# A graph layer, attention and a router as one software pipeline: the first stage written out in full, reordered, and some of its work moved or merged

## The chip, the cores and the metric

The kernel runs on one core of a Trainium2 chip. A core has five engines, each with its own instruction stream: TensorE (PE, matrix products and transposes into eight banks of PSUM), VectorE (DVE), ScalarE (ACT), GpSimd (POOL) and SyncE (SP, which here only issues transfers). They are ordered against each other by semaphores. The metric is device time in microseconds of one execution, and lower is better.

## The reference, cut to what matters

8,192 tokens (128 graphs of 64 nodes) of 128 channels go through four residual layers. The change touches the first two.

```python
x = x + adj @ (layernorm(x) @ Wg) + bg                      # graph layer 0, per graph of 64 nodes
h = layernorm(x)
x = x + ffn(h)
# ffn(h):  a = rmsnorm(h, w_ln1); q, k, v = a@wq, a@wk, a@wv; rope on q and k; 4 heads, 2 kv heads
#          y = softmax(causal(q k^T / sqrt(32))) v          # per graph
#          f = h + y @ wo
#          flat = rmsnorm(f, w_ln2)
#          p = softmax(flat @ router); top 2 of 8 experts, renormalised
#          return f + sum over the two experts of p * swiglu_e(flat)
# then graph layer 1 with adj scaled by row sums:  d = (adj.sum(-1)+1e-5)**-0.5;  d[:,None]*adj*d[None,:]
# then a second mixture: 6 experts of three layers, top 2
```

Two facts of it are used by the change. The logits of the router are linear in f, which is h plus y @ wo, and the order of a token's logits does not depend on its scale. And h is the row-normalised x, so it is `hp` (the same x, scaled for the first rmsnorm as well) times one number per token.

## The kernel before, in words

There are three stages. **Stage one** (L148 to L1237) does graph layer 0, attention, the router, and the scatter of every token's row into the slots of its two experts. It works on 16 groups of 512 tokens, each as four tiles of 128. **Stage two** (from L1240) runs 71 blocks of 256 slots through an expert each. **Stage three** gathers the experts' rows, and does graph layer 1 and the second mixture.

Stage one is a software pipeline. An engine's `body` holds one call for each step of a group, each for a group of another age, so that one iteration moves six groups one step on (`DEEP` is 5). `sweep` writes eight iterations out, runs eight in a loop of the engine (`Fori`; POOL's loop and others of two parities hold two iterations in the body), and writes out the last five: 21 iterations. The order of the calls in a `body` is the order of work on that engine, and semaphore counts order the engines against each other. A step works as follows.

- The first layernorm: DVE statistics (L554, L562, L570), a power on POOL for 1/sqrt (`rs_a`, L343), ACT scales (`xn`, L402).
- Graph layer: PE takes row sums of the adjacency (`deg`, L901), `xn` times adjacency (L916), times the weight (L932); DVE adds to the stream (L589).
- The second layernorm: DVE (L597, L605), POOL (`rs_b`, L352), ACT writes it twice, `hp` (L420) and `f_all` (L427).
- Projections: PE transposes `hp` (L946); ACT writes its rounded half `hT_hi` (L436), DVE the rest `hT_lo` (L631). Each of q, the rotated q, k and the rotated k is three products in the rounded format fp32r (L952), v is twelve (L1022).
- Rope on DVE (L639, L678, L687), then scores on PE (L1061 for the mask, L1067 for 32 small products, shown as 64 rows), maximum and difference on DVE (L660, L668), exp on ACT, transposes on PE (L1090), `prTc` on ACT, the products with v on PE (`y`, L1118).
- DVE divides (`rden` L696, `yn` L706), PE transposes (L1135) and multiplies with wo (L1152), DVE adds `f_all` (f2, L719) and later adds the sum to the stream (base, L725).
- Router: ACT squares (L482), POOL's power (`rr`, L360), ACT scales `flat` (L492); PE transposes f2 (L1167), ACT copies (L500), PE forms logits (L1182); DVE takes the top eight (L746, L754), one-hots, ranks (with PE at L1197 to L1200), and the slot of each token. POOL then issues eight indirect transfers a group (`slots_in`, L371), which scatter `flat`.

At the end the counts of the experts give the table by which stage two runs (L878 to L886, L1237). In stage two POOL issues small loads (`weights`, L1515), one of them after every third block at first, and takes the power of the degrees (L1516).

Of the kernel before, what the change touches and what calls it, by code (L numbers as in the profile page):

```python
# [20 lines left out]
P = 128  # L21
# [75 lines left out]
def build(nc, x, adj_t, gnn0_w, gnn0_b, ln1, ln2, wqkv, wo, router0, w13, w2, gnn1_w, gnn1_b,  # L97
# [7 lines left out]
    slots_in = nc.dram_tensor("slots_in", (ROWS, C), f32, kind="Internal").ap()  # L105
    slots_out = nc.dram_tensor("slots_out", (NBLK * R, C), f32, kind="Internal").ap()
# [9 lines left out]
    with ExitStack() as whole:  # L116
# [14 lines left out]
        base_all = sb("base_all", [P, NG * TG, C])  # L131
# [5 lines left out]
        deg_all = sb("deg_all", [P, NG * TG])  # L137
# [10 lines left out]
        with ExitStack() as ctx:  # L148
            sb, sem = sb_in(ctx), sem_in(ctx)
            f_all = sb("f_all", [P, NG * TG, C])  # L150
            gw, gb, wo_sb = sb("gw", [P, C]), sb("gb", [P, C]), sb("wo_sb", [P, C])
            one_raw, one2, gb2 = sb("one_raw", [NN, P]), sb("one2", [NN, P], f32r), sb("gb2", [NN, P], f32r)
            rw = sb("rw", [P, NE0])
            rws = sb("rws", [P, NE0])
            wq_raw = sb("wq_raw", [P, 576])
            wq_hi, wq_lo = sb("wq_hi", [P, 576], f32r), sb("wq_lo", [P, 576], f32r)
            trib, oneb = sb("trib", [P, P], bf16), sb("oneb", [P, P], bf16)
            identb, maskb = sb("identb", [P, P], bf16), sb("maskb", [P, NN], bf16)
            xn, adjt, tT, hp = (sb(n, [P, TG, C]) for n in ("xn", "adjt", "tT", "hp"))

            hT_hi, hT_lo = sb("hT_hi", [P, GT], f32r), sb("hT_lo", [P, GT], f32r)
            q_cos, q_sin, k_cos, k_sin = (sb(n, [P, GT]) for n in ("q_cos", "q_sin", "k_cos", "k_sin"))
            q_rot, k_rot = sb("q_rot", [P, GT]), sb("k_rot", [P, GT])
# [3 lines left out]
            yn, yT, f2, f2T = (sb(n, [P, TG, C]) for n in ("yn", "yT", "f2", "f2T"))  # L167
            junk = sb("junk", [P, TG, C])
            st_a, mv_a, rs_a, nm_a = sb("st_a", [P, TG, 6]), sb("mv_a", [P, TG, 2]), sb("rs_a", [P, TG]), sb("nm_a", [P, TG])
            var_a, var_b, mhalf = sb("var_a", [P, TG]), sb("var_b", [P, 2, TG]), sb("mhalf", [P, 2, TG])  # L170
            st_b, mv_b = sb("st_b", [P, TG, 6]), sb("mv_b", [P, TG, 2])
            rs_b, nmr = sb("rs_b", [P, 2, TG]), sb("nmr", [P, 2, TG])
            mx = sb("mx", [P, NH, TG])
            rden = sb("rden", [P, TG, NH])
            ss, ssv, rr2 = sb("ss", [P, TG]), sb("ssv", [P, TG]), sb("rr2", [P, TG])
            lg, top, topi = sb("lg", [P, TG, 8]), sb("top", [P, TG, 8]), sb("topi", [P, TG, 8], u32)
            topf, oh = sb("topf", [P, TG, 2]), sb("oh", [P, TG, 2, 8])
            sel, carry, carry_b = sb("sel", [P, TG, 8], bf16), sb("carry", [P, 8]), sb("carry_b", [P, 8], bf16)
            carry_f, full = sb("carry_f", [P, 8], bf16), sb("full", [1, 8])
            selsum = sb("selsum", [P, 8])  # L180
            rank, ohr, slotf = sb("rank", [P, TG, 8]), sb("ohr", [P, TG, 2, 8]), sb("slotf", [P, TG * 2])
            cnti = sb("cnti", [P, 8], i32)
            spare, spare2 = sb("spare", [P, 8]), sb("spare2", [P, 1])


            ld_x, ld_adj, ld_w, ld_w2, ld_v, ld_cst = (sem(n) for n in ("ld_x", "ld_adj", "ld_w", "ld_w2", "ld_v", "ld_cst"))
            zeroed = sem("zeroed")

            dve_w, pool_w = sem("dve_w"), sem("pool_w")
            dve_t, pe_t = sem("dve_t"), sem("pe_t")  # L190

            B_DEG = 7
            B_GNNT = 7
            B_GNN = 5
            B_HT = 6
            B_V = 6
            B_PQ = 1
            B_PQS = 6
            B_PK = 2
            B_PKS = 5  # L200
            B_PRT = (3, 0)
            B_Y = (1, 4)
            B_YT = 0
            B_WO = 0
# [2280 lines left out]
```

## Time and profile before

| | us |
|---|---|
| median of 3 runs (lowest, highest) | 975.92 (974.93, 981.17) |
| the profiled execution's own time | 976.01 |
| its span in the profile | 974.2 |
| busy PE, DVE, ACT, POOL in the span | 877.7, 708.7, 553.1, 430.1 |

The profiled execution is within 0.1 us of the median, and 1.8 us longer than its span; that difference is the same before and after any change inside the program. "Busy" counts instructions at work on an engine; waiting, branches, register instructions and the issue of a transfer are not in it. Ends of matrix products are modelled, so a stretch of products is measured from start to start. The granted clock is that of TensorE, 1.00 being 2.4 GHz and 0.50 being 1.2 GHz.

### The profile page before, as it was taken

To read this page: it belongs to the slowest core of one execution; us is meant where nothing else is said; L and a number is where in the kernel's file an instruction comes from. 1 tells how busy PE (TensorE), PEld (TensorE's weight loads), DVE (VectorE), ACT (ScalarE), POOL (GpSimd) and SP (SyncE) were. 2 spreads that over 40 slices of the span, in tenths; PEclk is the share of its full clock that TensorE was granted. 3 is DMA by queue.
4 is the path that set the end of the run, shared out by engine and by line. 5 is a ranking of instruction groups with operands and counts; after the bars stand their busy time and mean duration, and the time that the engine had idled before them with its cause. 6 is when DMAs were issued, how large, how long until landed. Compare 5 with 4: busy or idle time off the path is not lost.

```text
span 974.2 us, 23631 instructions
## 1 busy us (share of the span) xinstructions
PE 877.7 (90%) x6722; PEld 699.5 (72%) x6723; DVE 708.7 (73%) x2864; ACT 553.1 (57%) x1167; POOL 430.1 (44%) x428
## 2 busy tenths in 40 slices
PE   8999888988866599999999989799999999999998
PEld 7787777877755599999999988455555555555554
DVE  5888768877843599777777778687767676767663
ACT  4787667776743356666566644455544454445454
POOL 3256656766744715240010030765555555545310
PEclk9999989999975699999999999999999999999999
DMA  4511111122100477666666651333333333333322
GB/s 129 151 46 56 44 43 59 51 62 93 32 28 25 133 194 207 162 183 175 161 176 163 177 144 54 111 109 107 104 103 109 106 129 112 118 108 112 100 87 88
DMA packets 102414, 105.95 MB, mean 109 GB/s; under 512 B 27102, under 2 KB 86384, under 8 KB 100176
## 3 DMA queue, kind: packets, MB, share of 16 engines
q1 hardware_dynamic: 91808, 86.36, 30.5%
q0 software_dynamic: 8880, 18.19, 6.1%
q10 hardware_dynamic: 1664, 0.66, 0.3%
q8 instruction: 29, 0.48, 0.2%
q14 instruction: 33, 0.27, 0.1%
HBM read 79.94 MB, written 25.23 MB: 108 GB/s over the span
## 4 chain that ended last, share of the span: by engine, by line
PE 39%; issue 12%; POOL 8%; DVE 4%; another core or an unknown queue 2%; ACT 1%; DMA 0%; POOLq 0%; DVEq 0%; ACTq 0%
PE banks L2220 15%; PE banks L2257 10%; POOL expert_rows L1542 5%; PE banks L2381 3%; PE banks L2373 3%; PE banks L2349 2%; PE banks L2232 2%; POOL xb_c L1552 1%; PE banks L2289 1%; POOL rs_c L1560 1%; DVE xn_c L1907 1%; PE banks L2278 0%; PE banks L2306 0%; DVE st_d L1924 0%
## 5 line engine op out<-in xcount | busy, mean ns | idle before, releaser
L1542 POOL DMA_INDIRECT expert_rows<-slots_out,slot_c x128 | 145.6, 1137 | 86.8 <-DVE ys L1777 55.0
L371 POOL DMA_INDIRECT slots_in<-flat,slot_now x120 | 120.2, 1001 | 39.1 <-issue 39.1
L2220 PE MATMUL banks<-xT_hi,w_hi 128*128 128x256 f32 (+1 forms) x426 | 126.3, 296 | 0.8 <-issue 0.6
L2220 PE MATMUL banks<-xT_hi,w_lo 128*128 128x256 f32 (+1 forms) x426 | 120.1, 282 | 0.0
L2220 PE MATMUL banks<-xT_lo,w_hi 128*128 128x256 f32 (+1 forms) x426 | 119.7, 281 | 0.0
L2257 PE MATMUL banks<-w_sb,prod 128*128 (+1 forms) x852 | 106.6, 274 | 2.1 <-DVE ys L1777 2.1
L2257 PEld LDWEIGHTS banks<-w_sb,prod 128*128 128x128 f32 (+1 forms) x852 | 101.0, 191 | 2.4 <-issue 2.3
L2220 PEld LDWEIGHTS banks<-xT_hi,w_hi 128*128 128x128 f32 (+1 forms) x426 | 75.6, 177 | 1.5 <-issue 1.5
L2220 PEld LDWEIGHTS banks<-xT_lo,w_hi 128*128 128x128 f32 (+1 forms) x426 | 75.9, 178 | 0.0
L2220 PEld LDWEIGHTS banks<-xT_hi,w_lo 128*128 128x128 f32 (+1 forms) x426 | 75.6, 177 | 0.0
L1600 ACT ACTIVATE w_hi<-w_raw 128x684 fp32r<-128x684 f32 x71 | 54.9, 773 | 30.8 <-PE banks L2220 24.2
L1567 POOL TENSOR_TENSOR rs_d<-var_d,mhalf 128x4 f32<-128x4 f32 x16 | 17.9, 1119 | 117.5 <-DVE var_d L1940 117.5
L1609 ACT ACTIVATE xT_hi<-banks,ln 128x256 fp32r<-128x256 f32 x71 | 33.7, 474 | 56.3 <-PE banks L2232 56.3
L2349 PE MATMUL banks<-f_hi,ew_hi 128*128 128x512 f32 x96 | 64.1, 668 | 1.4 <-ACT prod L1626 1.0
L1794 DVE TENSOR_TENSOR w_lo<-w_raw,w_hi 128x684 fp32r<-128x684 f32 x71 | 61.9, 871 | 0.0
L1633 ACT ACTIVATE flat<-banks,eb 128x512 f32<-128x512 f32 x64 | 43.8, 686 | 24.6 <-DVE ys L1968 13.0
L1615 ACT ACTIVATE act<-banks 128x512 f32<-128x512 f32 x71 | 42.6, 600 | 21.1 <-PE banks L2220 20.1
L1777 DVE COPY ys<-banks 128x256 f32<-128x256 f32 x71 | 30.5, 429 | 31.4 <-PE banks L2257 30.5
L1552 POOL TENSOR_TENSOR xb_c<-x,gb 128x512 f32<-128x512 f32 x16 | 20.5, 1284 | 71.5 <-DVE x L1868 71.2
L1803 DVE TENSOR_TENSOR prod<-banks,act 128x512 f32<-128x512 f32 x71 | 49.0, 690 | 1.0 <-remote 1.0
L1791 DVE SCALAR_TENSOR_TENSOR xT_lo<-banks,ln,xT_hi 128x256 fp32r<-128x256 f32 x71 | 34.2, 482 | 19.1 <-ACT xT_hi L1609 13.9
L2289 PEld LDWEIGHTS banks<-gw,tT_c 128*128 128x128 f32 x120 | 17.1, 219 | 34.4 <-ACT tT_c L1640 17.2
(312 smaller groups left out, 2438.5 us busy)
## 6 DMA issues: line engine op xcount, KB each, us to landing
gate_bc<-gates_dram SPq DMA_DIRECT2D x16, 1536.0 KB
w_raw<-in_w SPq DMA_DIRECT2D x71, 342.0 KB
xs<-slots_in SPq DMA_DIRECT2D x71, 128.0 KB
slots_out<-ys SPq DMA_DIRECT2D x71, 128.0 KB
base_all<-in_x SPq DMA_DIRECT2D x16, 256.0 KB
out<-ob SPq DMA_DIRECT2D x16, 256.0 KB, 2.6
slots_in<-zrow SPq DMA_DIRECT2D x20, 128.0 KB
adjt<-in_adj_t SPq DMA_DIRECT2D x32, 64.0 KB
```

The lines of the kernel that those rows point to most:

```text
L371: G.indirect_dma_start(out=slots_in, out_offset=bass.IndirectOffsetOnAxis(ap=slot_now0[p][:, n:n + 1], axis=0), in_=flat[p][:, n // 2, :], ...
L1542: G.indirect_dma_start(out=rows[p][:, n, :], out_offset=None, in_=slots_out[0:filled(g) * R, :], in_offset=bass.IndirectOffsetOnAxis(ap=sl ...
L1600: S.activation(w_hi[:, u % 2, :], w_raw[:, u, :], ACT.Copy).then_inc(w_hi_done, 1)
L1609: S.activation(xT_hi[:, u % 2, :], banks[0][:, 0:R], ACT.Copy, scale=ln[:, 1:2]).then_inc(hi_done, 1)
L1615: S.activation(act1[:, par, 0:2, :].rearrange("p c r -> p (c r)"), banks[1 + 3 * par][:, :], ACT.Silu).then_inc(silu_done, 1)
L1633: S.activation(h2[n % 3][:, :], banks[B_B[n]][:, :], ACT.Relu, bias=eb2[:, n:n + 1]).then_inc(per["rb"].sem, 1)
L1791: V.scalar_tensor_tensor(xT_lo[:, u % 2, :], banks[0][:, 0:R], ln[:, 1:2], xT_hi[:, u % 2, :].bitcast(f32), ALU.mult, ALU.subtract).then_i ...
L1794: V.tensor_tensor(w_lo[:, u % 2, :], w_raw[:, u, :], w_hi[:, u % 2, :].bitcast(f32), ALU.subtract).then_inc(w_lo_done, 1)
L1803: V.tensor_tensor(prod[:, par, 0:2, :].rearrange("p c r -> p (c r)"), banks[3 + 3 * par][:, :], act1[:, par, 0:2, :].rearrange("p c r -> p ...
L2220: last = T.matmul(banks[bank][0:m, half * R:(half + 1) * R], ww[:, par, n * HIDP + c * P:n * HIDP + c * P + m], xx[:, par, :], start=q == ...
L2257: last = T.matmul(banks[7][:, t * P:(t + 1) * P], prod[0:widths[c], par, c, t * P:(t + 1) * P], w2_sb[0:widths[c], bass.ds(e * (KC * C) + ...
L2349: last = T.matmul(banks[B_A[n]][:, :], ww[:, w], ff[p][:, :], start=q == 0, stop=q == 2)
```

## The change

Stage one is written anew; stages two and three change in a few lines.

- All iterations are written out, with waits on constants. `DEEP` is 7, so there are 23 iterations, and the order of calls is another on every engine.
- The first layernorm runs in seven batches (`LN`: group 0, group 1, groups 2 and 3, then four times three groups) at iterations 0 to 3 and 5 to 7, and x is loaded early.
- q, k and their rotations are one f32 product each, from one f32 copy `hT`; `hT_lo` goes. v is four f32 products of 72 columns: 64 of v and 8 of the router. Rope's four multiplications become two of 1,024 columns, and the two sums one.
- wo gets 8 more columns (wo times the router), so the logits are the sum of columns of v, scaled, and columns of wo. The transposes of f2, their copy and the logits' products go.
- `f_all` is no longer written by ACT: f2 is formed by four scalar-tensor-tensor operations from `hp`, the ratio of the two scales, and wo's bank.
- The sum base goes to POOL, as 16 additions at the start of stage two.
- The row sums of the adjacency are made once, at the end of stage one: 2 MB are loaded, eight products run in four calls, ACT copies, SP writes 32 KB to DRAM and reads it back, PE transposes in block 8 of stage two and DVE adds the constant there.
- `carry` is kept in a slice of `sel_all`; small memsets (`held`), the operation `spare2` ahead of the scatters, and one of two operations in `rden` and `yn` go; adjacency, the router's tiles and `hp` get more buffers.

```diff
-            DEEP = 5
-            EVEN = 8
+            LN = ((0,), (1,), (2, 3), (4, 5, 6), (7, 8, 9), (10, 11, 12), (13, 14, 15))
+            LN_AT = (0, 1, 2, 3, 5, 6, 7)
+            DEEP = 7
...
-                for i in range(EVEN):
-                    body([i - k if i >= k else None for k in range(DEEP + 1)])
-                with engine.Fori(EVEN, NG) as i:
-                    body([i - k for k in range(DEEP + 1)])
-                for i in range(NG, NG + DEEP):
-                    body([i - k if i - k < NG else None for k in range(DEEP + 1)])
+                for i in range(NG + DEEP):
+                    body([i - k if 0 <= i - k < NG else None for k in range(DEEP + 1)], [b for b in range(len(LN)) if LN_AT[b] == i])
...
+                            for t in range(TG):
+                                n = g * TG + t
+                                last = V.scalar_tensor_tensor(f2_all[:, n, :], hp[g % 4][:, t, :], ratio[:, n:n + 1], wo_out[:, t // 2, t % 2, 0:C], ALU.mult, ALU.add)
...
-                            dve.wait_ge(at["logits"], g + 1)
-                            V.tensor_tensor(lg[:, :, :], banks[B_LOGITS][:, 0:TG * NN].rearrange("p (t e) -> p t e", t=TG)[:, :, 0:8],
-                                            rr2[:, :].unsqueeze(2).broadcast_to([P, TG, 8]), ALU.mult).then_inc(router.sem, 1)
+                            dve.wait_ge(at["wo"], upto("wo", g + 1))
+                            dve.wait_ge(at["vl"], upto("vl", g + 1))
+                            V.tensor_tensor(lg[g % 2][:, :, :].rearrange("p (j t) e -> p j t e", j=2), wo_out[:, :, :, C:],
+                                            v_logits[g % 2][:, :, :].rearrange("p (j t) e -> p j t e", j=2), ALU.add).then_inc(at["lg"], 1)
...
-                        for q, (w, h) in enumerate(((wq_hi, hT_hi), (wq_hi, hT_lo), (wq_lo, hT_hi))):
-                            last = T.matmul(banks[bank][:, :], w[:, n * P:(n + 1) * P], h[:, 0:GT], start=q == 0, stop=q == 2)
-                        last.then_inc(done, 1)
+                        T.matmul(banks[bank][:, :], wq[:, n * P:(n + 1) * P], hT[:, :], start=True, stop=True).then_inc(done, 1)
...
+                        for g in range(NG):
+                            s = slice(g * TG, (g + 1) * TG)
+                            G.tensor_tensor(base_all[:, s, :], f2_all[:, s, :], base_all[:, s, :], ALU.add).then_inc(based, 1)
...
+                                pool.wait_ge(based, NG)
                                 pool.wait_ge(y_copied, due_block)
                             pool.dma_start(dst, src).then_inc(ld_w, 16)
+                        pool.wait_ge(degrees, 1)
                         G.tensor_tensor(deg_all[:, :], deg_all[:, :], mhalf[:, :], ALU.pow).then_inc(prepared, 1)
...
                             dve.wait_ge(prepared, 8)
+                            dve.wait_ge(based, NG)
                             add0(0, 0)
```

How the order moves is seen in three places, each in the middle of stage one. PE, from the ranks to the products with v, one iteration. Before:

```order
L1197 MATMUL banks<-sel,trib 128x32
L1198 MATMUL banks<-carry_b,oneb 128x32
L1200 MATMUL banks<-sel,oneb 128x24
L1200 MATMUL banks<-sel,oneb 128x16
L1200 MATMUL banks<-sel,oneb 128x8
L1135 MATMUL banks<-cst,yn 128x128 x4
L1061 MATMUL banks<-maskb,identb 128x256 x4
L1067 MATMUL banks<-k_rot,q_rot 64x64 x32
L946 MATMUL banks<-cst,hp 128x128 x4
L1152 MATMUL banks<-wo_sb,yT 128x128 x4
L901 MATMUL banks<-cst,adjt 128x64 x4
```

Now (L919 is y, L891 the scores, L928 the transposes of y, L831 the projections):

```order
L956 MATMUL banks<-sel_all,trib 128x32
L957 MATMUL banks<-sel_all,oneb 128x32
L959 MATMUL banks<-sel_all,oneb 128x24
L959 MATMUL banks<-sel_all,oneb 128x16
L959 MATMUL banks<-sel_all,oneb 128x8
L919 MATMUL banks<-v_diag,prT 64x66 x16
L885 MATMUL banks<-maskb,identb 128x256 x4
L891 MATMUL banks<-qk_rot 64x64 x32
L823 MATMUL banks<-cst,hp 128x128 x4
L928 MATMUL banks<-cst,yn 128x128 x4
```

y and the scores now follow the ranks directly, and the transposes of y stand three calls behind y instead of one behind the ranks; L901, L1167 and L1182 have no successor.

POOL, one iteration and the start of the next. Before (`rr` is the scale of `flat`, L371 a scatter):

```order
L370 TENSOR_TENSOR spare<-mhalf 128x1
L371 DMA slots_in<-flat,slot_now 69632x128 x3
L360 TENSOR_TENSOR rr<-ssv,mhalf 128x4
L371 DMA slots_in<-flat,slot_now 69632x128 x2
L352 TENSOR_TENSOR rs_b<-var_b,mhalf 128x8
L371 DMA slots_in<-flat,slot_now 69632x128 x3
L343 TENSOR_TENSOR rs_a<-var_a,mhalf 128x4
```

Now (L319 is `rr`, L314 `rs_b`, L329 a scatter):

```order
L314 TENSOR_TENSOR rs_b<-var_b,mhalf 128x8
L329 DMA slots_in<-flat,slot_now 69632x128 x5
L319 TENSOR_TENSOR rr<-ssv,mhalf 128x4
L329 DMA slots_in<-flat,slot_now 69632x128 x3
L314 TENSOR_TENSOR rs_b<-var_b,mhalf 128x8
L329 DMA slots_in<-flat,slot_now 69632x128 x5
```

`rs_a` and `spare` no longer stand between the scatters of two groups; the five in a row are one group's, and the three behind `rr` are the last two of it and the first of the next group.

DVE, around the wait for y. Before:

```order
L547 MEMSET spare 128x1
L554 BN_STATS st_a<-base_all 128x6 x4
L766 TENSOR_TENSOR oh<-topf,cst 128x64
L696 RECIPROCAL rden<-banks 128x8 x2
L784 CAST carry_b<-carry 128x8
L774 TENSOR_TENSOR sel<-oh 128x32
L706 TENSOR_TENSOR yn<-banks,rden 128x256 x2
L625 SCALAR_TENSOR_TENSOR nmr<-mv_b,rs_b 128x8
L547 MEMSET spare 128x1
L562 BN_AGGR mv_a<-st_a 128x2 x4
L805 TENSOR_TENSOR rank<-banks,cst 128x32
L789 TENSOR_REDUCE selsum<-sel 128x8
```

Now (L603 is `rden`, L611 `yn`, L706 to L713 the slots, L529 to L544 the second layernorm):

```order
L523 TENSOR_TENSOR base_all<-banks,base_all 128x512
L695 TENSOR_TENSOR rank<-banks,cst 128x32
L557 TENSOR_TENSOR ratio<-rs_b,inv_h 128x4
L529 BN_STATS st_b<-base_all 128x6 x4
L701 TENSOR_TENSOR ohr<-oh,rank 128x64
L603 RECIPROCAL rden<-banks 128x16
L706 TENSOR_REDUCE slots_f<-ohr 128x8
L536 BN_AGGR mv_b<-st_b 128x2 x4
L713 CAST slot_now<-slots_f 128x8
L611 TENSOR_TENSOR yn<-banks,rden 128x512
L543 TENSOR_SCALAR var_b<-mv_b 128x4
L544 TENSOR_SCALAR var_b<-mv_b 128x4
```

The slots of the older group and a part of the second layernorm stand between `rden` and `yn`, and statistics of the second layernorm fill the place ahead of `rden`, where before the first layernorm's stood.

## Rows read from the trace of the kernel before

**Rows 1.** Windows: stretch, length, busy (instructions) PE, PEld, DVE, ACT, POOL, clock, DMA, GB/s
```profile
164.06:251.55 87.49, 76.75 (x950) 66.29 (x950) 71.48 (x346) 65.06 (x175) 60.12 (x61) 0.96 0.21 65
251.55:308.79 57.24, 41.08 (x468) 34.08 (x467) 31.80 (x137) 29.02 (x81) 30.34 (x33) 0.76 0.10 31
338.45:600.00 261.55, 258.34 (x2223) 257.71 (x2224) 204.53 (x411) 153.34 (x276) 50.48 (x49) 0.99 0.63 168
600.00:974.00 374.00, 340.55 (x1347) 201.51 (x1345) 260.81 (x1296) 184.70 (x322) 182.43 (x172) 0.95 0.32 105
```

**Rows 2.** Timeline, DVE, L696: start, us, operation, [idle before <-releaser]
```profile
41.29 0.21 DVE L696 RECIPROCAL rden<-banks 128x8 f32<-128x8 f32 x1 [0.59 <-PE banks L1118]
...
88.62 0.21 DVE L696 RECIPROCAL rden<-banks 128x8 f32<-128x8 f32 x1 [1.71 <-remote]
...
108.35 0.21 DVE L696 RECIPROCAL rden<-banks 128x8 f32<-128x8 f32 x1 [4.14 <-remote]
...
164.06 0.28 DVE L696 RECIPROCAL rden<-banks 128x8 f32<-128x8 f32 x2 [1.71 <-remote]
...
308.79 0.21 DVE L696 RECIPROCAL rden<-banks 128x8 f32<-128x8 f32 x1 [4.26 <-PE banks L1118]
```

**Rows 3.** Groups of instructions, DVE, 164.06 to 251.55 (five groups of tokens)
```profile
L554 DVE BATCH_NORM_STATS2 st_a<-base_all 128x6 f32 x16 | 3.5, 274 | 0.0
...
L631 DVE TENSOR_TENSOR hT_lo<-banks,hT_hi 128x512 fp32r<-128x512 f32 x5 | 3.4, 685 | 0.4 <-ACT hT_hi L436 0.4
...
L696 DVE RECIPROCAL rden<-banks 128x8 f32<-128x8 f32 x11 | 1.6, 184 | 13.3 <-remote 10.9 <-PE banks L1118 2.4
```

**Rows 4.** Timeline, PE, one iteration of the loop
```profile
169.04 1.00 PE L901 MATMUL banks<-cst,adjt 128*128 128x64 f32 x8
...
172.14 0.60 PE L1167 MATMUL banks<-cst,f 128*128 128x128 f32 x4
...
172.50 0.48 PE L952 MATMUL banks<-hT_hi,wq_hi 128*128 128x512 f32 x1
...
173.98 1.00 PE L1182 MATMUL banks<-rws,f2T 128*128 128x64 f32 x8
```

**Rows 5.** Timeline, PE, f32 products of 512 columns in stage three
```profile
711.28 1.02 PE L2373 MATMUL banks<-h,ew 128*128 128x512 f32 x2
712.14 1.02 PE L2373 MATMUL banks<-act,ew 128*128 128x512 f32 x2
```

**Rows 6.** Timeline, POOL, first and last of one iteration's eight scatters
```profile
77.33 1.05 POOL L371 DMA_INDIRECT slots_in<-flat,slot_now  x1 [0.56 <-issue]
...
89.13 0.97 POOL L371 DMA_INDIRECT slots_in<-flat,slot_now  x1 [0.30 <-issue]
```

**Rows 7.** Timelines, PE and POOL, the stream of score products L1067 and a scatter
```profile
74.23 0.91 PE L1067 MATMUL banks<-k_rot,q_rot 32*64 32x64 f32 x64
...
267.98 0.56 PE L1067 MATMUL banks<-k_rot,q_rot 32*64 32x64 f32 x34
...
274.61 0.55 PE L1067 MATMUL banks<-k_rot,q_rot 32*64 32x64 f32 x12 [0.94 <-issue]
...
272.54 0.97 POOL L371 DMA_INDIRECT slots_in<-flat,slot_now  x1 [0.30 <-issue]
```

**Rows 8.** Timeline, SP, the first load of stage two
```profile
327.86 3.88 SPq L1431 DMA_DIRECT2D xs<-slots_in  x4
```

**Rows 9.** Timeline, POOL, loads that wait in stage two
```profile
354.97 0.56 POOL L1515 DMA_DIRECT2D gate_bc<-in_e_w  x1 [9.91 <-DVE ys L1777]
...
366.49 0.55 POOL L1515 DMA_DIRECT2D ew<-in_e_w  x1 [10.97 <-DVE ys L1777]
```

**Rows 10.** Page, costliest groups and DMA issues (KB each, us to landing)
```profile
L1552 POOL TENSOR_TENSOR xb_c<-x,gb 128x512 f32<-128x512 f32 x16 | 20.5, 1284 | 71.5 <-DVE x L1868 71.2
...
L1791 DVE SCALAR_TENSOR_TENSOR xT_lo<-banks,ln,xT_hi 128x256 fp32r<-128x256 f32 x71 | 34.2, 482 | 19.1 <-ACT xT_hi L1609 13.9
...
out<-ob SPq DMA_DIRECT2D x16, 256.0 KB, 2.6
```

More of the change, by code:

```diff
@@ L166, in build @@
             prT = sb("prT", [P, 2, TG, P])
[L167 to L179, printed above, removed]
@@ new lines, in build @@
+            var_b, rs_b = sb("var_b", [P, NG, 2, TG]), sb("rs_b", [P, NG, 2, TG])
+            nmr, inv_h, ratio = (sb(n, [P, NG * TG]) for n in ("nmr", "inv_h", "ratio"))
+            ss, ssv, rr2 = (sb(n, [P, NG * TG]) for n in ("ss", "ssv", "rr2"))
+            mx, rden = sb("mx", [P, NH, TG]), sb("rden", [P, TG, NH])
+            v_logits, lg, top, rank = ([sb(f"{n}{i}", [P, TG, 8]) for i in range(2)] for n in ("v_logits", "lg", "top", "rank"))
+            topi, topf = [sb(f"topi{i}", [P, TG, 8], u32) for i in range(2)], [sb(f"topf{i}", [P, TG, 2]) for i in range(2)]
@@ L421, in hp_, with hTc @@
                             last.then_inc(at["hp"], 1)
-                    def f_(g):
+                    def hTc(g):
                         if g is not None:
-                            act.wait_ge(at["nmr"], g + 1)
-                            for t in range(TG):
-                                last = S.activation(f_all[:, bass.ds(g * TG + t, 1), :].rearrange("p o c -> p (o c)"), stream(g, t), ACT.Identity,
-                                                    scale=rs_b[:, 0, t:t + 1], bias=nmr[:, 0, t:t + 1])
-                            last.then_inc(at["f"], 1)
@@ new lines, in deg_ @@
+                    def deg_(j0):
+                        if j0 == 0:
+                            pe.wait_ge(at["qks"], upto("qks", NG))
+                            pe.wait_ge(ld_adjn, 16)
+                        for j in range(j0, j0 + 2):
+                            last = T.matmul(banks[B_DEG][0:16, :], halves[:, 7 - j:23 - j], adjn[:, 8 * j:8 * j + 8, :].rearrange("p t n -> p (t n)"), start=j == 0, stop=j == 7)
+                        if j0 == 6:
+                            last.then_inc(at["deg"], 1)
@@ new lines, in body @@
+                    def body(g, new):
+                        if g[3] == 0:
+                            router_of_wo(1)
+                        pk(g[4])
+                        prT_(g[5])
+                        if g[5] == NG - 1:
+                            deg_(0)
+                        v(g[4])
+                        gnn(g[2])
+                        rank_(g[6])
+                        y(g[5])
+                        if g[5] == NG - 1:
+                            deg_(2)
+                        scores(g[4])
+                        hT_(g[3])
```

1128 lines of the change are left out of this document (461 added, 667 removed).

## The prediction

> **What bounds the kernel now.** I read the windows first [rows 1]. Stages two and three, from 338 us on, are PE's: it is busy 258 of 261.6 us and 341 of 374. The change leaves their products as they are, so what it is worth is decided ahead of that, in stage one. There no engine fills the time. Over five groups of the loop, 164.06 to 251.55, a group takes 17.5 us, in which PE is busy 15.35, DVE 14.30, ACT 13.0 and POOL 12.0 (each busy time of the row by five).
>
> Then the times at which DVE starts on y, one per group, as a clock of the pipeline [rows 2]: group 0 at 41.29, group 3 at 88.62, group 15 at 308.79. From group 3 to 15 are 12 groups in 220.2 us, 18.35 each. Three things make that more than the engines' work. The first pass of the loop ends at 108.35, 19.7 us after the start before it, with DVE idle for 4.1. In the loop DVE waits for y at nearly every group, 10.9 us in five groups by the releaser "remote", some 1.7 of it even where y's products are long issued [rows 2, 3]. And the last three groups take 57.2 us, 19.1 each [rows 1], with less work in flight.
>
> From y of group 15 to the first load of stage two, at 327.86, are 19.1 us [rows 2, 8]: transposes, wo, f2, the squares, the power, the top eight, ranks, counts.
>
> **The change, per group in the steady state.** PE loses the row sums, 1.00; the transposes of f2, 0.36 from start to start; and the logits' products, 1.00 [rows 4]. The twelve projections cost 2.96, twice the 1.48 us that six take from 172.50 to 173.98. In their place come four in f32. The nearest row is stage three's: two rows make one product, and such a pair takes 0.86 from start to start [rows 5], so four take 3.44, or 0.48 more. Twelve products of v become four wider ones, and wo's grow by 8 columns; I count both at zero, between a loss of about 0.1 (wo) and a gain of under 0.5 (v). PE: 15.35 - 1.00 - 0.36 - 1.00 + 0.48 = 13.5.
>
> One rule speaks against this edit. By the Trainium skill's "FP8 and Floating Point Precision", section "TensorE Precision Notes", a true FP32 product makes four passes where a rounded one makes one. As an estimate from that page, the projections would be 2.96 * 4/3 = 3.95 and PE 14.0; the pair's measured 0.86, against 0.74 for three rounded products, agrees in direction but gives 16 per cent, not a third.
>
> DVE loses `hT_lo`, 0.68, the base sum of the same shape, 0.68, and from group 7 on the first layernorm, of which the statistics alone are 3.5 us for 16, so 0.88 per group [rows 3]. f2 becomes four operations of 128 columns: the nearest row is one of 256 at 0.482 [rows 10], so f2 costs between what it did (0.68) and 1.93; I take 1.2, nearer the middle as these are half as wide, so +0.5. Fewer `rden`, `yn` and rope operations and memsets against new small ones are put at zero (they can only be a gain of some tenths). DVE: 14.30 - 0.68 - 0.68 - 0.88 + 0.5 = 12.6.
>
> POOL loses `rs_a` and the extra operation ahead of the scatters. What stays is eight scatters, `rr` and `rs_b`, which took 77.33 to 90.10 back to back [rows 6], with 0.3 to the next: 13.1. ACT loses four activations and one copy and stays far below.
>
> So three engines come out at 12.6, 13.1 and 13.5, and 13.5 is the floor. I do not take the floor. DVE's wait for a y already issued has nothing in the diff that removes it; 12.6 and 1.7 are 14.3, and with a few tenths for ranks 14.5. That also leaves POOL 1.4 us free per group, and PE 1.0. **I take 14.5**, between 13.5 and the 17.5 of now.
>
> **Start, drain and tail.** To group 0's y: less on PE, more statistics early, x loaded sooner; zero, within 3 us. Groups 0 to 3 took 47.3 us. The batches of three groups cost DVE two groups' statistics extra in each of three iterations, 1.8 us, about what `hT_lo` and the base sum give back; zero. Groups 3 to 12: nine at 14.5 = 130.5. The last three: less work is in flight, so 13 each, 39, if the stall described below does not come back; before they were 57.2. Group 15's y: 88.6 + 130.5 + 39 = 258.1 instead of 308.8, a gain of 50.7.
>
> The tail keeps its chain: f2, squares, power, top eight, ranks. The logits leave, but they ran beside the squares and the power, so nothing is won. New is the way of the row sums through DRAM: a copy, a write and a read, each transfer at about the 2.6 us of the nearest row [rows 10]. They start when wo of the last group is done, several us behind its y, and 0.6 + 2 * 2.6 fits into the rest of 19.1. Zero; if that cover is gone, up to 5 us.
>
> **Stage two.** The 16 additions on POOL are as large as the row of 1.284 [rows 10], 20.5 us together. They stand ahead of the small loads. POOL waits there 9.9, 11.0 and more us for expert blocks [rows 9], so the first load comes about 11 us late and the third on time; zero. If the first weights' lateness passes to the power and casts, it still has until stage three. The wait for row sums in block 8 falls into the same idle time.
>
> The profiled execution took 976.0, the median of the runs is 975.9. 976.0 - 50.7 = **925 us**.
>
> **Rivals.**
>
> *A, the floor holds.* If the wait for y goes with the new order (`rden` now stands later, behind statistics), PE's 13.5 sets the pace in all twelve groups but the last three at 12.5: 121.5 + 37.5 = 159, y of group 15 at 247.6, a gain of 61.2: 915. For it: DVE has other work to do before it asks. Against: three engines within 1 us rarely overlap that well.
>
> *B, the waits stay.* The freed time turns into waiting: PE, DVE and POOL wait for one another round the ring of ranks, slots, scatters and buffers, and only the loop's first passes and half the drain are won. 17 per group: 204, a gain of 16: 960. For it: now, too, a group takes 2 us more than its busiest engine.
>
> *C, slower.* The stream of score products, 64 rows, takes 0.91 us when POOL is not scattering (74.23). In the written-out drain it met scatters and took from 267.98 to 275.16, 7.2 us, with gaps that nothing in the profile releases; it ended about when the last scatter of that run (272.54 to 273.51) had been carried out [rows 7]. In the loop the two missed each other: POOL stood in its gap between two groups' scatters. The change shrinks that gap from some 4 us to 1.4. If every stream met scatters and paid 6.3 more, a group would take 20.8, twelve 250, and the kernel 1,005. It decides at 18.35 per group, a price of 3.9 each. Against it: scatter 0 of a group waits for the slots, which DVE makes only behind `rden`, and the scores follow y directly on PE, so they still fall into POOL's wait; and a late PE makes that wait longer, which shifts the pace towards 15 or 16 rather than 21.
>
> *D, a cover fails.* The row sums' way through DRAM or the additions show with 5 to 15 us: 930 to 940, inside the range.
>
> **Chances.** The forecast (915 to 940, with D) 0.55; A and better 0.13; B, or part of the stall of C (940 to 966) 0.18; nothing won 0.06; C or another loss 0.08. The range reaches from below A's 915, less the gain put at zero for v and small operations (0.5 for twelve groups, 6 us, and some start), to B less a little: 905 to 957. Within 1 per cent, about 10 us, this kernel's measurement cannot be told from no change. Faster by more than that 0.86, the same 0.06, slower 0.08.
>
> **What would show it.** In the changed profile the starts of `rden` (L603) should lie 14 to 15 us apart from group 3 to 12, and the last near 258; the first near 41. The idle time of DVE ahead of `rden` tells the forecast (1.5 to 2) from A (under 0.5). The score products (L891) in 0.9 us, or with gaps of "issue" beside a scatter, decide C. From the last `rden` to SP's first load of slots should be 19 us, and POOL's additions should end before its first wait for a third block. From the first block of stage two to the end nothing should move, some 636 us. It would be wrong if stage two itself grew, or if a buffer's wait that no row shows set the pace.

## The result: slower by 1.5 per cent, and the profile after

| | us |
|---|---|
| predicted (range) | 925 (905 to 957) |
| median after (lowest, highest of 10) | 992.34 (986.58, 996.95) |
| median before on the same chip (10) | 976.02 |
| ratio (95% interval) | 1.0153 (1.0117 to 1.0189) |
| profiled execution, its span | 996.93, 995.1 |

Ratios, here and below, leave out executions in a slower state that the chip shows at times, whatever the kernel.

The windows of the changed kernel answer to [rows 1]. Their columns are the stretch, its length, the busy time of PE, PEld, DVE, ACT, POOL, the granted clock, the DMA share and GB/s. The first line covers the groups from y(3) to y(12), the second the last three, the third one instruction in stage two.

```profile
91.95:238.77 146.82, 131.94 (x1492) 101.62 (x1492) 108.23 (x442) 94.98 (x260) 104.31 (x91) 0.92 0.18 54
238.77:302.76 63.99, 44.34 (x410) 28.84 (x391) 28.41 (x112) 22.35 (x64) 31.60 (x30) 0.71 0.08 27
333.58:352.77 19.19, 2.54 (x23) 2.35 (x21) 19.19 (x2) 2.07 (x5) 19.19 (x17) 0.67 0.13 40
```

The timeline of DVE at `rden`, which answers to [rows 2], gives the clock of the pipeline (start, us, operation):

```profile
43.40 0.24 DVE L603 RECIPROCAL rden<-banks 128x16 f32<-128x16 f32 x1
...
91.95 0.26 DVE L603 RECIPROCAL rden<-banks 128x16 f32<-128x16 f32 x1
...
238.77 0.24 DVE L603 RECIPROCAL rden<-banks 128x16 f32<-128x16 f32 x1
...
302.76 0.26 DVE L603 RECIPROCAL rden<-banks 128x16 f32<-128x16 f32 x1 [1.56 <-PE banks L919]
```

From group 3 to 12 a group takes 146.82 / 9 = 16.31 us: faster than before, but not the 14.5 of the forecast. The last three take 64.0, more than the 57.2 of before. Group 15's y comes 6.0 us earlier than in [rows 2], where 50.7 were forecast.

**Where stage one lost it.** One iteration's score products (L891) and what follows them on PE, with what the idle time ended on in brackets, and then POOL in the same microseconds (L329 is a scatter, L319 `rr`):

```profile
206.65 0.85 PE L891 MATMUL banks<-qk_rot 32*64 32x64 f32 x36
207.97 0.29 PE L891 MATMUL banks<-qk_rot 32*64 32x64 f32 x2 [0.47 <-issue]
208.73 0.25 PE L891 MATMUL banks<-qk_rot 32*64 32x64 f32 x1 [0.47 <-issue]
209.45 0.34 PE L891 MATMUL banks<-qk_rot 32*64 32x64 f32 x4 [0.48 <-issue]
210.23 0.52 PE L891 MATMUL banks<-qk_rot 32*64 32x64 f32 x21 [0.43 <-issue]
210.68 1.11 PE L823 MATMUL banks<-cst,hp 128*128 128x128 f32 x4
...
214.99 3.60 PE L831 MATMUL banks<-hT,wq 128*128 128x512 f32 x8
...
205.87 1.05 POOL L329 DMA_INDIRECT slots_in<-flat,slot_now  x1 [0.19 <-issue]
207.23 0.97 POOL L329 DMA_INDIRECT slots_in<-flat,slot_now  x1 [0.30 <-issue]
208.51 0.97 POOL L329 DMA_INDIRECT slots_in<-flat,slot_now  x1 [0.30 <-issue]
...
215.28 0.97 POOL L329 DMA_INDIRECT slots_in<-flat,slot_now  x1 [0.30 <-issue]
216.55 0.98 POOL L329 DMA_INDIRECT slots_in<-flat,slot_now  x1 [0.30 <-issue]
```

The 64 rows, 0.91 us in [rows 7] where POOL was idle, take 4.03 here, in pieces with gaps that nothing in the profile releases. The length goes by the scatters whose data moves meanwhile: of the nine streams from 91.93 on, four with two scatters took 2.4 to 2.6 us until the next product, four with three took 4.0 to 4.4, and one with five took 4.7. In four of the nine no load of instructions moved at all, so there at least the gaps are not such loads. The projections at 214.99 run beside scatters too, without a gap. Over the run, the page puts 20.8 us of idle time down to "issue" ahead of these products:

```profile
L891 PE MATMUL banks<-qk_rot 32*64 32x64 f32 x1024 | 32.7, 244 | 21.2 <-issue 20.8
```

The granted clock falls behind the longer of these stalls. It was 1.00 from 193.49 to 206.65, 0.98 in the stall, and 0.51 (the 1.2 GHz level) in the 3.4 us after it, where L823 takes 1.11 us and 0.66 in the iteration before. Behind each of the five streams of 4 us or more it was 0.50 to 0.63 for 3.4 us; behind the four of about 2.5 it stayed at 1.00, as in the last line, which holds the same products one iteration earlier:

```profile
193.49:206.65 13.16, 12.51 (x139) 9.38 (x139) 11.58 (x48) 10.39 (x29) 9.99 (x9) 1.00 0.48 154
206.65:210.68 4.03, 2.17 (x65) 1.50 (x65) 1.71 (x13) 1.76 (x6) 3.40 (x4) 0.98 0.17 53
210.68:214.06 3.38, 3.38 (x19) 3.38 (x17) 2.55 (x3) 1.09 (x2) 2.58 (x4) 0.51 0.06 22
194.12:196.19 2.07, 2.04 (x19) 1.80 (x17) 2.04 (x6) 1.69 (x5) 1.16 (x2) 1.00 0.04 8
```

**Where stage two lost it.** DVE, POOL, PE and SP around the additions:

```profile
332.97 0.69 DVE L1597 TENSOR_TENSOR prod<-banks,act 128x512 f32<-128x512 f32 x1 [0.36 <-PE banks L2014]
333.58 19.19 DVE L1541 SCALAR_TENSOR_TENSOR x2a<-x2a 128x2 f32<-128x2 f32 x1
352.81 0.16 DVE L1542 TENSOR_TENSOR x2a<-x2a 128x2 f32<-128x2 f32 x1
...
333.15 19.60 POOL L1291 TENSOR_TENSOR base_all<-f_all,base_all 128x512 f32<-128x512 f32 x16
...
334.62 1.50 PE L2054 MATMUL banks<-w_sb,prod 128*128 x12
354.22 0.66 PE L2029 MATMUL banks<-cst,xs 128*128 128x128 f32 x2 [18.10 <-DVE xT_lo L1585]
...
321.53 2.37 SPq L1218 DMA_DIRECT2D xs<-slots_in  x3
```

An operation on two numbers per partition, whose neighbour of the same size one line on takes 0.16 us, took 19.19: it began 0.43 us behind the first of POOL's 16 back-to-back additions and ended with the last. `xT_lo` stood behind it on DVE, and PE waited 18.10 for that, then ran at a granted clock of 0.59 for 3.8 us. The first load is 6.3 us earlier than in [rows 8]; the last `ys` of the first mixture comes at 622.7, against 607.7 before.

### The profile page after: what moved, and what is told of

Its sections match the earlier page's. It is cut to its first block, busy times and chain, and to the rows that moved or that the text cites. A ratio compares the mean times of both kernels' runs of the same rounds, so it can differ in the third digit from the quotient of the medians.

```text
span 995.1 us, 21549 instructions
## 1 busy us (share of the span) xinstructions
PE 874.4 (88%) x6290; PEld 662.1 (67%) x6291; DVE 707.0 (71%) x2672; ACT 516.3 (52%) x1072; POOL 453.2 (46%) x424
## 4 chain that ended last, share of the span: by engine, by line
PE 34%; issue 15%; POOL 10%; DVE 6%; another core or an unknown queue 2%; ACT 1%; POOLq 0%; DMA 0%; DVEq 0%; ACTq 0%
PE banks L2014 15%; PE banks L2054 9%; POOL expert_rows L1334 6%; PE banks L2178 2%; DVE x2a L1541 2%; PE banks L2029 2%; POOL xb_c L1344 2%; PE banks L2170 2%; POOL rs_c L1352 1%; PE banks L2146 1%; PE banks L2086 1%; DVE xn_c L1700 1%; PE banks L2065 1%; DVE st_d L1717 0%
## 5 line engine op out<-in xcount | busy, mean ns | idle before, releaser
L329 POOL DMA_INDIRECT slots_in<-flat,slot_now x120 | 122.7, 1023 | 45.8 <-issue 36.5
L831 PE MATMUL banks<-hT,wq 128*128 128x512 f32 x128 | 63.4, 637 | 2.8 <-DVE sc L597 2.7
L1407 ACT ACTIVATE act<-banks 128x512 f32<-128x512 f32 x71 | 42.6, 600 | 22.2 <-PE banks L2014 19.6
L1344 POOL TENSOR_TENSOR xb_c<-x,gb 128x512 f32<-128x512 f32 x16 | 20.5, 1284 | 71.4 <-DVE x L1661 71.1
L891 PE MATMUL banks<-qk_rot 32*64 32x64 f32 x1024 | 32.7, 244 | 21.2 <-issue 20.8
```

The source lines that it names most:

```text
L329: G.indirect_dma_start(out=slots_in, out_offset=bass.IndirectOffsetOnAxis(ap=slot_now0[g % 2][:, n:n + 1], axis=0), in_=flat[g % 2][:, n / ...
L831: T.matmul(banks[bank][:, :], wq[:, n * P:(n + 1) * P], hT[:, :], start=True, stop=True).then_inc(done, 1)
L1344: G.tensor_tensor(xb[:, :, :], x2[:, :, :], gb[:, :].unsqueeze(1).broadcast_to([P, TG, C]), ALU.add).then_inc(at["xb"], 1)
L1407: S.activation(act1[:, par, 0:2, :].rearrange("p c r -> p (c r)"), banks[1 + 3 * par][:, :], ACT.Silu).then_inc(silu_done, 1)
```

## The experiments

Two theories. **Starvation**: the indirect scatters starve PE's streams of small products (the products wait although no engine holds them up), and the changed order makes them meet in nearly every group. **Port**: POOL's additions hold DVE off at an operation that reads two operands from SBUF. The rivals: POOL's own work, or any transfer, sets the pace; the additions cost through POOL's late loads; writing the loops out is itself the cause. The table has all runs; "pace" is y(3) to y(12) by nine (for runs with held scatters y(4) to y(11) by seven), "stage two" the first load of slots to the last `ys` of the first mixture, and ratios are to the kernel before on the same chip.

| run | pace | last three | y(15) | first load | stage two | median, ratio (95%) |
|---|---|---|---|---|---|---|
| before | 18.1 | 57.2 | 308.8 | 327.9 | 279.9 | 976.0 |
| after | 16.3 | 64.0 | 302.8 | 321.5 | 301.2 | 992.3, 1.015 (1.012 to 1.019) |
| e1_base_on_dve | 17.5 | 64.5 | 314.4 | 333.2 | 279.1 | 981.1, 1.013 (1.005 to 1.022) |
| e2_scatter_after_scores | 15.7 | 63.9 | 298.3 | 317.4 | 303.1 | 993.0, 1.024 (1.015 to 1.033) |
| e3_held_scatters | 12.25 | | | | | 1,075.9 |
| e4_adds_in_before | 18.1 | 57.1 | 309.3 | 328.4 | 299.5 | 991.3, 1.021 (1.010 to 1.031) |
| e2b_gap | 16.8 | 48.5 | 289.8 | 308.6 | 298.4 | 982.9, 1.012 (1.002 to 1.022) |
| e5_plain_stores | 12.25 | | | | | 1,070.8 |
| e6_adds_spaced | 16.3 | 62.8 | 302.2 | 321.0 | 283.6 | 969.0, 0.998 (0.995 to 1.002) |
| e7_gap_spaced | 17.0 | 48.1 | 290.5 | 309.3 | 282.6 | 960.8, 0.989 (0.979 to 0.998) |
| e8_rstd_first | 17.8 | 50.9 | 301.4 | 320.1 | 280.6 | 968.8, 1.000 (0.996 to 1.004) |
| e9_pool_plain | 12.25 | | | | | 1,071.6 |
| e10_unrolled_before | 16.6 | 59.6 | 297.5 | 316.6 | 280.7 | 969.5, 0.999 (0.994 to 1.003) |

**The base sum back on DVE (e1_base_on_dve).** The 16 additions of POOL go; DVE makes the sum in stage one:

```diff
+                        base_(g[5])
...
-                            G.tensor_tensor(base_all[:, s, :], f2_all[:, s, :], base_all[:, s, :], ALU.add).then_inc(based, 1)
```

> The changed kernel with one part undone: the base sum is made by VectorE in stage one again (one 128x512 addition per group, 0.68 us), and the 16 additions on GpSimd at the start of stage two go. Theory P (port): VectorE's scalar-tensor-tensor L1541, two inputs in SBUF, could not start until GpSimd's sixteen additions were over (19.2 us instead of 0.15), and TensorE stood for 18.1 us. Then stage two loses that stall: from the first load of slots to the end some 20 us less, while stage one gains at most 16 times 0.6 = 10 us. Total 972 to 980, against 992. Rival Q (the stage-two loss is from the detour of the row sums through DRAM, or from late small loads): the stall before the third block stays, total 992 to 1,002.

Stage two went back to 279.1 us, within 1 of before, so its whole loss hangs on the additions. But stage one lost: every score stream from group 3 on now took 4.3 to 4.9 us, where in the changed kernel about every second one took 2.5. What the additions took out of stage one was worth 11.7 us at y(15).

**The additions alone, in the kernel before (e4_adds_in_before).** 16 multiplications by one of the same size on POOL, at the same place:

```diff
+                            G.tensor_tensor(base_all[:, s, :], base_all[:, s, :], cst[:, C_ONE:C_ONE + 1].unsqueeze(2).broadcast_to([P, TG, C]), ALU.mult).then_inc(based, 1)
```

> The kernel before, with nothing of the change but sixteen GpSimd operations of 128x512 (the stream times 1.0) at the place where the change puts its sixteen additions. Theory P: VectorE's L1749 (two inputs in SBUF) waits for all of them, TensorE stands for 15 to 20 us, total 991 to 997 against 976. Rival Q' (the additions fit into GpSimd's idle time, as the prediction said): 975 to 978.

Stage two grew by 19.6 us, from 279.9 to 299.5. The timeline of DVE shows the same small operation held, and the row behind it at its usual 0.16:

```profile
340.12 15.48 DVE L1754 SCALAR_TENSOR_TENSOR x2a<-x2a 128x2 f32<-128x2 f32 x1
355.64 0.16 DVE L1755 TENSOR_TENSOR x2a<-x2a 128x2 f32<-128x2 f32 x1
```

So additions or multiplications on POOL at this place hold DVE off with nothing else changed. PE's wait was 14.47 of the 19.6; a granted clock of 0.60 in the 7.9 us behind it cost an estimated 3 more (7.9 times the missing 0.40).

**The additions one by one (e6_adds_spaced).** All 16 stay on POOL, one after each expert block:

```diff
-                        for g in range(NG):
+                        def base(g):
...
+                            pool.wait_ge(y_copied, g + 1)
...
+                                while summed < due_block:
+                                    base(summed)
+                                    summed += 1
```

> The changed kernel, with the sixteen additions of stage two issued one per expert block (each waits for the output of one more block) instead of back to back. Theory P: no VectorE operation waits longer than one addition, so the 18.1 us stall of TensorE goes and at most some 3 us come back as short waits: total 971 to 977 against 992, stage one as in the changed kernel. Rival: VectorE loses up to 1.28 us in each of sixteen blocks, and a block of 3.69 us grows by as much: total 985 to 992.

The operation took 0.15 us again, ahead of the first addition, and each addition now stands by itself:

```profile
333.61 0.15 DVE L1551 SCALAR_TENSOR_TENSOR x2a<-x2a 128x2 f32<-128x2 f32 x1
...
337.93 1.47 POOL L1293 TENSOR_TENSOR base_all<-f_all,base_all 128x512 f32<-128x512 f32 x1
341.21 1.29 POOL L1293 TENSOR_TENSOR base_all<-f_all,base_all 128x512 f32<-128x512 f32 x1 [1.81 <-DVE ys L1579]
```

This run also shows which of DVE's operations are held beside the addition at 341.21, and which are not:

```profile
341.05 0.47 DVE L1595 SCALAR_TENSOR_TENSOR xT_lo<-banks,ln,xT_hi 128x256 fp32r<-128x256 f32 x1
341.44 1.79 DVE L1598 TENSOR_TENSOR w_lo<-w_raw,w_hi 128x684 fp32r<-128x684 f32 x1
...
395.79 11.10 POOL L1318 TENSOR_TENSOR deg_all<-deg_all,mhalf 128x64 f32<-128x64 f32 x1
398.73 0.86 DVE L1598 TENSOR_TENSOR w_lo<-w_raw,w_hi 128x684 fp32r<-128x684 f32 x1
```

`w_lo` takes both its inputs from SBUF and `xT_lo` one of them from PSUM (`banks`). Of the sixteen `w_lo` that overlapped an addition, eleven took 1.40 to 1.79 us instead of 0.86; all fifteen such `xT_lo` kept their 0.47 to 0.48. That is what the port theory says and a general hold on DVE does not. It does not go for every POOL operation: beside the power `deg_all`, 11.10 us long, `w_lo` kept its 0.86.

Stage two is 283.6: of 21.3 us lost, 17.6 came back. The rest of the change, with its stage one unmended, is then level with the kernel before.

**No scatters in stage one's body (e3_held_scatters).** Those of groups 0 to 9 are issued at its end; in each one's place POOL runs a small power that takes about as long:

```diff
+                            if g < 10:
+                                G.tensor_tensor(no_dma[:, g * 8 + n, :], mhalf[:, 0:4], mhalf[:, 0:4], ALU.pow)
+                            else:
+                                late(g, n)
```

> The changed kernel with the scatters of groups 0 to 9 held back until the end of stage one; in the place of each GpSimd does a power of 128x4 (1.04 us, about as long as a scatter's 1.0). Nothing is left out; the total grows by some 100 us by itself (80 scatters at 1.28), so only stage one up to group 9 or 10 is read. Theory S: the score products take 0.9 us without gaps while no scatter is in flight, and a group takes 13 to 14.5 us from group 3 to 10, against 16 before. Rival R (written-out code): gaps of 1 to 4 us per group as in the changed kernel, 16 us per group. Rival U (GpSimd being busy at all, by any instruction): the gaps stay too.

In the stretch without scatters a group takes 12.25 us. Its window, the scores on PE, and POOL's substitutes (five of 0.98):

```profile
101.60:162.90 61.30, 61.30 (x815) 47.52 (x815) 59.45 (x247) 53.05 (x147) 57.64 (x51) 1.00 0.06 13
...
126.12 0.91 PE L904 MATMUL banks<-qk_rot 32*64 32x64 f32 x64
...
129.57 4.90 POOL L331 TENSOR_TENSOR no_dma<-mhalf 128x4 f32<-128x4 f32 x5
```

PE is busy all 61.30 us at a clock of 1.00, and POOL 57.64 of them. So a busy POOL is not what starves PE: with no scatter, 4.1 us per group go. POOL's 57.64 are 11.5 a group, though, and its eight scatters and two powers take 13.1 [rows 6]: with the scatters in place no order can reach 12.25. The changed kernel shows where the 4.1 were: the nine streams from 91.93 on took 2.5 to 4.8 us, 3.6 on the mean, 2.7 over 0.91. The slow clock behind the five longer ones makes about 1.0 more per group, as an estimate from the granted clock in the stretches between the streams (what it lacked of 1.00, times their length, by nine). In one such stretch the same products took 3.38 us and 2.07 at full clock.

**Which part of a scatter (e5_plain_stores, e9_pool_plain).** Both are e3 with the 64 KB of each held scatter moved to other memory by a plain transfer: from SyncE's queue once POOL reaches that place, or from POOL's own queue (the edit shown, e9's):

```diff
-                                G.tensor_tensor(no_dma[:, g * 8 + n, :], mhalf[:, 0:4], mhalf[:, 0:4], ALU.pow)
+                                pool.dma_start(plain_dram[(g * 8 + n) * P:(g * 8 + n + 1) * P, :], flat_all[:, g * TG + n // 2, :]).then_inc(plain, 16)
```

> As the run with held scatters (groups 0 to 9), and each held scatter's 64 KB is also written, at the time at which it would have run, by a plain store on SyncE's queue to a spare place in memory. Only stage one up to group 9 or 10 is read. If the transfers themselves starve TensorE's stream, the score products show gaps again and a group takes about 16 us. If it is the indirect transfer as GpSimd issues it (its descriptors made in software), the products take 0.9 us and a group about 12.2 us as with held scatters.

> The scatters of groups 0 to 9 are held to the end of stage 1, and in the place of each POOL issues one plain transfer of the same 64 KB to other memory. Read by stage 1 up to group 9 alone. If it is the indirect form that starves PE's stream of small products, the scores take 0.9 us and a group 12.2 us as with no transfers; if any transfer that POOL issues does it, the scores take 2.5 to 4.5 us and a group 16 us.

Both gave 12.25 us a group. In e9, one group's five transfers on POOL, and a stream of scores (53 packets of other such transfers moved during it):

```profile
130.26 2.72 POOL L333 DMA_DIRECT2D plain_dram<-flat_all  x5
...
126.87 0.91 PE L906 MATMUL banks<-qk_rot 32*64 32x64 f32 x64
```

e9 is the test that counts: packets of POOL's plain transfers moved during every stream from y(4) to y(11), and each took 0.9 us. e5 says less, as its stores went out eight at a time behind the scores: they moved beside only two of those streams (174.20 and 186.45), which took 0.9 too. So the bytes are not it, and neither are plain transfers of POOL's queue: it is the indirect scatters. One reserve stands: in e9 POOL issued its transfers ahead of and behind those streams, in the changed kernel during them, so POOL's own work on a scatter and the data's scattered way are not told apart, and what in them starves PE is not shown. The scatters of the later groups, which were left in place in all three, stalled the last streams (4.3, 9.6 and 4.9 us in e3). Another cause exists as well: in e3 the stream at 87.95 took 2.4 us with no scatter in flight, in one gap of 1.21, while the 2 MB load for the row sums filled the DMA engines.

**Keeping the two apart (e2_scatter_after_scores, e2b_gap, e7_gap_spaced, e8_rstd_first).** POOL waits for the scores before a group's first scatter. The first try named a group one iteration too old, whose scores were always done:

```diff
+                        if g[4] is not None:
+                            pool.wait_ge(at["scores"], upto("scores", g[4] + 1))
```

> The changed kernel with one wait added: GpSimd holds a group's scatters 1, 7, 0 and what follows until TensorE has finished the score products of the same iteration. Theory S (scatters starve the dense stream of score products): the products take 0.9 us again without gaps, a group takes about 15 us (GpSimd's 13.1 and some 1.7 of waiting) instead of 16.3, the last three groups 15 to 16 instead of 21; the last start on y comes near 275 instead of 303, and the total falls by 25 to 30 to 962 to 968. Rival R (the gaps come with the written-out code, whatever GpSimd does): the gaps stay at 1 to 4 us per group, GpSimd waits longer, total 992 or more.

It did not take hold: POOL never waited for the scores there (993.0, streams of 2.5 to 5.2). With `g[3]` the wait takes hold:

> As the run with scatters after the scores, with the wait moved to where it can act: that run's wait asked for score products of an iteration that was already past when GpSimd came to it, so scatters went on beside the products. Here GpSimd holds scatters 1, 7, 0 and what follows until the score products that run at that time are issued. Theory S: no scatter is issued in that stretch, the products take 0.9 to 1.5 us instead of 2.5 to 5, a group takes about 15 us instead of 16.3 (13.1 of GpSimd's own and 1.7 of waiting), the last start on y comes near 275 to 285, and the total is 970 to 978 instead of 992 (the stall of stage two stays). Rival V (the gaps only move: GpSimd's late scatters now meet another dense stream, or set the pace): group 16 us or more, total 990 or more.

The scores fell to 0.9 to 1.3 us, one 3.4. The last three groups came down from 64.0 to 48.5 us, but the pace between did not improve (16.8). e7 puts this wait and the spaced additions together:

> Both mends at once: GpSimd's wait for the score products, and the additions one per block. If S and P hold they add: 992 less about 18 for stage two and less 14 to 22 for stage one, 952 to 960, which would be below the kernel before. Rival: the stage-one mend gives nothing, 972 to 976.

960.8 us, below the kernel before (0.989, 0.979 to 0.998): the best version here. Its groups of instructions from 150 to 230 (five groups of tokens) show what took the stall's place:

```profile
L329 POOL DMA_INDIRECT slots_in<-flat,slot_now x40 | 42.5, 1063 | 27.0 <-PE banks L893 16.9 <-issue 10.1
...
L383 ACT ACTIVATE hp<-base_all,nmr,rs_b 128x128 f32<-128x128 f32 x18 | 7.5, 481 | 10.3 <-DVE nmr L552 10.3
...
L873 PE MATMUL banks<-wq,hT 128*128 128x72 f32 x40 | 6.0, 298 | 10.3 <-DVE qk_sin L563 8.7 <-issue 1.6
```

POOL waits 3.4 us a group for the scores; the second layernorm's power stands behind the held scatters, ACT's `hp` waits for it, and PE two steps on. The first row also says that POOL is now full: 42.5 busy and 27.0 waiting, with 12 of powers, make up the 80 us, so its own 12.9 us and the wait of 3.4 are the 16.2 of a group there. Only less work on POOL, or a shorter wait, can shorten that. e8 puts the power ahead of the held scatters:

```diff
+                        rstd1(g[1])
...
-                        rstd1(g[1])
```

> Scatters held until the scores of four groups back are done, additions spaced over the blocks, and now the power of the second layernorm (rs_b) ahead of the held scatters on POOL. If the 16.2 us per group that were left there are this power's waiting behind the scatters (DVE's mean waited 11.4 us in five groups for it), the pace goes to about 14.5 us and the kernel to some 945 us. Rival: POOL's own 13 us of scatters and powers with the wait for the scores set the pace, and rs_b now waits for the variances and delays the scatters: pace stays at 16, about 960 us.

That missed: the pace went to 17.8. From 91 to 290 us PE stood 35.2 us ahead of the 32 products of y, against 5.8 in e7. Of these, 8.2 are gaps beside scatters, which now fall on this stream of small products (2.7 in e7); 27.0 are waits for ACT's `prT`, which itself waits for something that the profile does not name. What delays `prT` is not shown. PE, and the scatters beside y:

```profile
176.04 0.59 PE L921 MATMUL banks<-v_diag,prT 128*64 128x66 f32 x11 [1.60 <-ACT prT L421]
176.88 0.29 PE L921 MATMUL banks<-v_diag,prT 128*64 128x66 f32 x2 [0.25 <-issue]
178.35 1.37 PE L921 MATMUL banks<-v_diag,prT 128*64 128x66 f32 x19 [1.18 <-issue]
...
175.08 0.97 POOL L329 DMA_INDIRECT slots_in<-flat,slot_now  x1 [0.31 <-issue]
176.35 0.97 POOL L329 DMA_INDIRECT slots_in<-flat,slot_now  x1 [0.30 <-issue]
```

**Writing out alone (e10_unrolled_before).** The kernel before without loops, the order of its work kept:

```diff
-            EVEN = 8
+            EVEN = NG
```

> The kernel before with stage 1 written out instead of its loops, the order of the work unchanged. If writing out by itself made the score products starve, they take 3 to 5 us from the first groups on and the kernel is 20 us or more slower. If it is the shrunken gap between POOL's scatters, they stay at 0.9 us where POOL is idle, and writing out only takes away the late first pass of the loop: 968 to 976 us.

The scores of groups 0 to 8 stay at 0.9 us, where they fall between two groups' scatters; from group 9 on five of seven took 1.5 to 4.0. PE's scores, and the scatters of POOL on both sides of them:

```profile
140.81 0.91 PE L1059 MATMUL banks<-k_rot,q_rot 32*64 32x64 f32 x64
...
139.00 0.97 POOL L363 DMA_INDIRECT slots_in<-flat,slot_now  x1 [0.30 <-issue]
...
143.89 1.05 POOL L363 DMA_INDIRECT slots_in<-flat,slot_now  x1 [0.56 <-issue]
```

So writing out alone does not bring the stall into the steady part; the new order, which shrank the gap between the scatters, does. In the profile y(15) came 11.3 us earlier than in [rows 2], but the medians differ by 1.1 us (ratio 0.994 to 1.003). The unchanged third stage took 373.2 us in this profile and 366.5 in that of before, so 6.7 of the 11.3 went there; whether writing out gains anything stays open.

## Why the prediction was wrong

Its sum against the profile, step by step:

| step | forecast | measured | miss |
|---|---|---|---|
| y(3) | 88.6 | 91.95 | +3.3 |
| nine groups | 130.5 | 146.8 | +16.3 |
| last three | 39 | 64.0 | +25.0 |
| y(15) to first load | 19.1 | 18.8 | -0.3 |
| stage two | 279.9 | 301.2 | +21.3 |
| stage three | 366.5 | 372.4 | +5.9 |

These add up to 71.5, and 925.3 + 71.5 = 996.8, within 0.2 us of the profiled execution. The last line cannot be put down to the change: the third stage of the kernel before took 366.5 in its own profile, and the same instructions 373.2 in e10.

**First failed step: "they still fall into POOL's wait".** The prediction had the mechanism as rival C, with its place and rows, and put it aside by an argument on order: scores right behind y on PE, scatter 0 only behind `rden`. The argument was about one group. On POOL the scatters of the older group were still in flight when the next scores came, since the gap between two groups' scatters had shrunk, as the same paragraph said: in the stream shown, from 206.65, those at 205.87 and 207.23 are the older group's. Nor did scatter 0 wait long enough: DVE made its slots at 207.49, and it ran at 208.51, still inside the stream. The price was not the 6.3 us per stream that the rival named but 2.7, with an estimated 1.0 more for the slow clock behind the longer streams. That is nearly the 3.9 from which C was to decide, but it lies on 12.25 (e3), not on 14.5: at 16.3 per group, below C's deciding point of 18.35, this alone would still have been a gain.

**Second: 13 us for each of the last three groups "if the stall does not come back".** It came back, with streams of 4.3 to 4.7 us and a clock of 0.71. With the scatters held off the scores they take 16.0 (e7), so of the 25 us some 16 are the stall and 9 a forecast that was too short anyway.

**Third, and what turned the gain into a loss: the additions at zero.** The cover named was POOL's idle time. It was real, but it is the wrong resource: the additions held off those of DVE's operations that take two inputs from SBUF (e6), and the first of them waited for all sixteen. The row of one addition was in hand, 1.284 us [rows 10], and 16 of them are the 20.5 that the text named, near the 19.60 that they took and DVE stood still for. Rival D let the additions show with 5 to 15 us, and the only path that the text named for them was late loads; the runs showed 21.3, through DVE. The rule is in the Trainium skill, "SBUF — State Buffer", section "Who interferes with whom": the ports that DVE and GpSimd share are an exclusive lock, and a DVE instruction with two SBUF inputs contends over them with a GpSimd instruction that reads SBUF. The trace agrees for the additions, with 19.19 us behind sixteen of them in a row, and differs for the power of 11.10 us in e6, beside which `w_lo` kept its 0.86.

**What held.** The first y came at 43.4 (41.3 forecast, within 3); the tail at 18.8, so the row sums' way through DRAM was covered; four f32 projections took 3.44 us from start to start (129.82 to 133.26 in e3), as estimated from [rows 5]. The estimate in the prediction from the Trainium skill's "FP8 and Floating Point Precision", section "TensorE Precision Notes", 3.95, was too high. v's four wider products took 0.94 (134.13 to 135.07 there) against 1.34 before (175.62 to 176.96), a gain of 0.4, inside its bound. The floor of PE was put too high: 13.5, where e3 runs at 12.25 with PE busy throughout. POOL's 13.1 was near: its own work in e7 is 12.9 a group, and there it is part of what sets the pace.

## What to carry to other kernels

Before work moves to GpSimd "because it idles", list what VectorE runs in the same microseconds with two operands in SBUF, and put GpSimd's additions or multiplications one by one between such places, never back to back (a long power did no harm here). Before an order is changed, draw the indirect transfers and the streams of many small products on one line of time over several groups: here a gap of some 4 us on POOL between two groups' scatters was what kept most streams of scores at 0.9 to 1.3 us, and no count of busy time showed that it was needed. A wait that keeps two things apart has its own queue behind it, and adds to the time of the engine that waits: look at what stands behind the waiting instruction, and at whether that engine is now full.

## What was not expected of the hardware

- A stream of 64 small products takes 0.9 us alone and, in the changed kernel, 2.5 to 5.2 beside indirect scatters (9.6 in e3 and 10.9 in e5, in the last groups), while products of 512 columns run beside the same scatters without a gap, and plain transfers of the same bytes on POOL's queue leave the stream at 0.9 (e9).
- After a stall of 4.0 us the granted clock was 0.51 for 3.4 us, having been 1.00 before it; after stalls of 2.5 us it stayed at 1.00.
- DVE's operation on two numbers per partition waited out 16 back-to-back POOL additions, 19.19 us.
- POOL's power `rr` takes 1.04 or 1.05 us in seven groups of the changed kernel (204.63, for one) and 2.02 to 2.11 in the other nine (220.22): just those where DVE's `qk_rot` (L584, both inputs in SBUF, 1.22 us) had begun less than 0.1 us before it (220.20). So the hold goes the other way as well.
